# Attention masks of a two-layer graph network: words transposed by a DMA instead of TensorE

**Trace summary.** How to read it: one execution, slowest core, us unless ns; L and a number is a source line. 1 busy time by engine, 2 the same in 40 slices (tenths; PEclk the granted TensorE clock), 3 DMA queues, 4 the chain that set the end, 5 groups by cost and what they waited for, 6 DMA issues and landing times.

```text
span 412.9 us, 11989 instructions
## 1 busy us (share of the span) xinstructions
PE 388.3 (94%) x4530; PEld 378.8 (92%) x4530; DVE 361.0 (87%) x691; ACT 330.7 (80%) x609; POOL 268.7 (65%) x316
## 2 busy tenths in 40 slices
PE   4889999999999999999999999999999999999980
PEld 2788999999999999999998999999999999999970
DVE  3899889987888998988989999799899999899883
ACT  4878994958779697887978799969989797979810
POOL 5744296693968959597681218577767677685731
PEclk9899999999999999999999999999999999999995
DMA  7999949999999999999800000000000000000000
GB/s 135 103 105 105 105 31 102 104 71 98 72 100 103 75 100 79 98 89 95 71 15 2 14 15 2 10 18 2 28 2 27 2 25 0 25 0 27 2 26 17
DMA packets 39166, 21.68 MB, mean 53 GB/s; under 512 B 2128, under 2 KB 39120, under 8 KB 39120
## 3 DMA queue, kind: packets, MB, share of 16 engines
q0 software_dynamic: 33792, 16.78, 51.7%
q1 hardware_dynamic: 4240, 3.25, 2.8%
q10 hardware_dynamic: 1088, 1.05, 0.8%
HBM read 69.31 MB, written 2.10 MB: 173 GB/s over the span
## 4 chain that ended last, share of the span: by engine, by line
PE 52%; DVE 20%; issue 12%; POOL 10%; DMA 2%; ACT 1%; DVEq 0%; POOLq 0%; ACTq 0%
PE acc L1406 49%; DVE neg L957 5%; DVE split L940 3%; DVE pos L969 3%; DMA enc<-in_adj 2%; PE tb L1302 2%; DVE packs L814 1%; ACT neg L728 1%; POOL scr L400 1%; POOL scr L398 1%; POOL scr L419 1%; POOL scr L416 1%; POOL scr L403 1%; DVE scr L985 1%; POOL scr L427 1%
## 5 line engine op out<-in xcount | busy, mean ns | idle before, releaser
L1406 PE MATMUL acc<-wmov,pos 128*128 128x195 bf16 x2000 | 344.2, 248 | 4.8 <-DVE pos L969 3.6
L1406 PE MATMUL acc<-wmov,neg 128*128 128x195 bf16 x2000 | 344.1, 248 | 0.0
L728 ACT ACTIVATE neg<-srcb,dcol 128x512 int8<-128x512 f32 x512 | 300.3, 779 | 0.0
L1406 PEld LDWEIGHTS acc<-wmov,pos 128*128 128x128 fp8e5 x2000 | 196.1, 98 | 9.2 <-DVE pos L969 6.3
L1406 PEld LDWEIGHTS acc<-wmov,neg 128*128 128x128 fp8e5 x2000 | 196.0, 98 | 2.4 <-issue 1.0
L969 DVE SCALAR_TENSOR_TENSOR pos<-mask_t,neg 128x512 uint32<-128x512 uint32 x128 | 102.1, 798 | 13.1
L957 DVE SCALAR_TENSOR_TENSOR neg<-mask_t,neg 128x512 uint32<-128x512 uint32 x128 | 105.3, 822 | 3.9 <-ACT neg L728 2.0
L539 POOL DMA_DIRECT2D enc<-in_adj x64 | 49.0, 769 | 8.8 <-PE tb L1302 4.1
L398 POOL TENSOR_TENSOR scr<-scr,acol 128x260 f32<-128x260 f32 x14 | 13.3, 948 | 57.7 <-issue 43.3
L985 DVE TENSOR_REDUCE scr<-acc 128x130 f32<-128x390 f32 x60 | 32.2, 559 | 5.6 <-PE acc L1406 4.0
L381 POOL TENSOR_TENSOR split<-val,bcol 128x520 f32<-128x520 f32 x15 | 16.5, 1103 | 22.7 <-DVE scr L443 12.1
(11 more groups left out here) (156 smaller groups left out, 344.1 us busy)
## 6 DMA issues: line engine op xcount, KB each, us to landing
enc<-in_adj POOLq DMA_DIRECT2D x64, 256.0 KB, 11.3
x_chunks<-in_x ACTq DMA_DIRECT2D x4, 256.0 KB, 5.4
x_rows<-xout SPq DMA_DIRECT2D x8, 128.0 KB, 5.9
resid<-x_rows SPq DMA_DIRECT2D x8, 128.0 KB, 2.1
out<-xout SPq DMA_DIRECT2D x8, 128.0 KB, 1.7
resid<-in_a SPq DMA_DIRECT2D x1, 64.0 KB, 4.5
ablk<-in_a SPq DMA_DIRECT2D x4, 0.2 KB, 5.5
resid<-in_w SPq DMA_DIRECT2D x2, 16.0 KB, 6.4
```

The source lines that it names most:

```text
L728: ins = nc.scalar.activation(signed[:, k % SR, b // 2, :, b % 2], srcb[:, q % 2, :], ACT.Sign, bias=dcol[:, layer, c:c + 1])
L1406: ins = nc.tensor.matmul(acc[t][:, side * WP:side * WP + WC], m[:, b // 2, t * P:(t + 1) * P, b % 2], wmov[:, layer, c, side * WP:side * W ...
```

**Old kernel.**

| | before |
|---|---|
| time, median of 3 | 414.63 us (414.15 to 415.81) |
| profiled execution | 414.51 us, its span 412.9 us |
| TensorE (PE) busy | 388.3 us, 94% |
| VectorE (DVE) busy | 361.0 us, 87% |
| ScalarE (ACT) busy | 330.7 us, 80% |
| GpSimd (POOL) busy | 268.7 us, 65% |
| mean granted clock of TensorE | 0.984 |
| first masking operation of the second layer starts | 220.9 us |

**Task.**

```python
def reference(x, adj, L0_gnn_a, L1_gnn_W, L1_gnn_a):        # x 4096 x 64 float32, adj 4096 x 4096 int32 of 0 and 1
    def _L0_gnn_ref(h, adj, a):
        src, dst = h @ a[:64, 0], h @ a[64:, 0]
        e = src[:, None] + dst[None, :]
        e = jnp.where(e > 0, e, 0.01 * e)
        e = jnp.where(adj > 0, e, -9e15)
        return jax.nn.softmax(e, axis=1) @ h
    def _L1_gnn_ref(h, adj, W, a):
        Wh = h @ W
        e = (Wh @ a[:64, 0])[:, None] + (Wh @ a[64:, 0])[None, :]
        e = jnp.where(adj > 0, jax.nn.leaky_relu(e, negative_slope=0.2), -9e15)
        return jax.nn.elu(jax.nn.softmax(e, axis=1) @ Wh)
    x = _layernorm(x + _L0_gnn_ref(x, adj, L0_gnn_a), axis=-1)
    x = _layernorm(x + _L1_gnn_ref(x, adj, L1_gnn_W, L1_gnn_a), axis=-1)
    return x
```

**Change tried.** The transposes of pairs leave TensorE. VectorE packs a pair into 16-bit halves laid out for it (two operations, one for each half of the words), and SyncE issues a DMA transpose from packs straight into mask_t; the copy out of PSUM is gone. This holds for supertiles 1 to 7 and for steps 4 to 7 of supertile 0; steps 0 to 3 are still turned one by one. A pair is packed two pairs ahead of its use, and the loads are issued a pair further ahead as well. The bytes of neg and pos, and the views that read them, are laid out to match.

```diff
--- before.py
+++ after.py
@@ -28,9 +28,12 @@
 WORD = 0xFFFFFFFF
 NOT_BINARY = 0xC3C3C3C3
 NARROW = 0xC4C4C4C4
+NARROW16 = 0xC4C4
 BIT = (0x20202020, 0x04040404)
 WEAKER = 2.0 ** 7
 EPI = (13, 16)
+SINGLES = 4
+EARLY = (KB - SINGLES) // KP
 CENTRES = 1
 LEAD = 2
 LATE_LOOKS = (2, 4, 6)
@@ -80,7 +83,7 @@
 
         mask_t = sb("mask_t", [P, NQ, NU, TI * P], U32)
         enc = sb("enc", [P, NU, TI, UW], F32)
-        packs = sb("packs", [P, 2, TI, P], U32)
+        packs = sb("packs", [P, 2, TI, 2, P], U16)
         odd = sb("odd", [P, 2, TI * P], U32)
         neg = sb("neg", [P, SR, NB * ROWS], I8)
         pos = sb("pos", [P, MR, NB * ROWS], I8)
...
@@ -250,13 +254,13 @@
         encw = enc[:, :, :, :].bitcast(U32)
         mask_looks = mask_t[:, :, :, :].rearrange("p q (v h) i -> p (q v) h i", h=2)
         enc16 = enc[:, :, :, :].bitcast(BF16)
-        packs16 = packs[:, :, :, :].bitcast(BF16)
-        turned32 = tb[:, :, :, :].rearrange("p h t i -> p (h t i)").bitcast(U32)
+        pieces16 = enc[:, :, :, :].bitcast(U16).rearrange("p u t (s c h) -> p u s t h c", s=KP, h=2)
+        turned32 = tb[:, :, :, :].rearrange("p t h i -> p (t h i)").bitcast(U32)
         neg32, pos32 = neg[:, :, :].bitcast(U32), pos[:, :, :].bitcast(U32)
-        halves = dict(h=2, b=NB // 2)
-        signed = neg[:, :, :].rearrange("p r (h i b) -> p r h i b", **halves)
-        neg8 = neg[:, :, :].bitcast(E5M2).rearrange("p r (h i b) -> p r h i b", **halves)
-        pos8 = pos[:, :, :].bitcast(E5M2).rearrange("p r (h i b) -> p r h i b", **halves)
+        halves = dict(t=TI, h=2, b=NB // 2)
+        signed = neg[:, :, :].rearrange("p r (t h i b) -> p r t h i b", **halves)
+        neg8 = neg[:, :, :].bitcast(E5M2).rearrange("p r (t h i b) -> p r t h i b", **halves)
+        pos8 = pos[:, :, :].bitcast(E5M2).rearrange("p r (t h i b) -> p r t h i b", **halves)
         part = scr[:, 0, :].rearrange("p (t s c) -> p t s c", t=TI, s=2)
         num = scr[:, 1, 0:TI * FD].rearrange("p (t c) -> p t c", t=TI)
         tmp = scr[:, 1, TI * FD:2 * TI * FD].rearrange("p (t c) -> p t c", t=TI)
@@ -312,21 +316,22 @@
 
         def pairs(q, m):
 
-            return NU * (q - 1) + m + 1
-
-        def pieces(q, m):
-
-            return KB + pairs(q, m)
-
-        def next_pair(q, m):
-
-            return (q, m + 1) if m < NU - 1 else (q + 1, 0)
+            return NU * (q - 1) + m + 1 + EARLY
+
+        def flips(q, m):
+
+            return NU // 2 * (q - 1) + m // 2 + 1 + EARLY // 2
 
         def pair_ahead(layer, q, k):
 
-            if layer == 1 or k % KP or is_last(q) and k == KB - KP or is_first(q) and k < KB - KP:
+            if layer == 1 or not is_first(q) and k % KP:
                 return None
-            return next_pair(q, k // KP)
+            if is_first(q):
+                return {2: (0, 2), 4: (0, 3), 6: (1, 0), 7: (1, 1)}.get(k)
+            m = k // KP + 2
+            if is_last(q) and m >= NU:
+                return None
+            return (q, m) if m < NU else (q + 1, m - NU)
 
         def mask_at(block):
 
@@ -500,9 +505,23 @@
                 sp.wait_ge(stored, 16 * NQ)
                 sp.dma_start(resid[:, :, :].rearrange("p t d -> p (t d)"), x1_v[q]).then_inc(res_landed, 16)
 
+            def flip(q, m):
+
+                sp.wait_ge(packed, pairs(q, m))
+                apart(sp, q)
+                sp.dma_start_transpose(mask_t[:, q, m, :].bitcast(U16).rearrange("p (g i) -> p g i", i=P),
+                                       packs[:, m % 2, :, :, :].rearrange("p t h c -> p (t h c)")).then_inc(flipped[m % 2], 16)
+
             def body(layer, q):
+                if layer == 0:
+                    flip(q, 2)
+                    flip(q, 3)
+                if layer == 0 and not is_last(q):
+                    flip(q + 1, 0)
                 if before(layer, q) is not None:
                     store(*before(layer, q)[0:2])
+                if layer == 0 and not is_last(q):
+                    flip(q + 1, 1)
                 if layer == 1:
                     load_resid(q)
 
@@ -530,7 +549,7 @@
 
             def load_adj(q, u, halves=range(KP)):
 
-                if is_second(q):
+                if is_second(q) and KP * u < SINGLES:
                     pool.wait_ge(turned, KP * (u + 1))
                 elif later(q):
                     pool.wait_ge(packed, pairs(q - 1, u))
@@ -561,13 +580,16 @@
                         pool.wait_ge(proj_low, j + 1)
                 if i % KP == 1:
                     load_adj(1, i // KP)
+            load_adj(2, 0)
 
             def body(layer, q):
                 done = before(layer, q)
                 stages = {0: epilogue_sums, 1: epilogue_empty_rows, 2: epilogue_divide, 4: epilogue_norm,
                           5: epilogue_end}
 
-                loads = {0: (0,), 3: (1,), 5: (2,), 6: (3,)} if layer == 0 and not (is_first(q) or is_last(q)) else {}
+                loads = {0: (1,), 3: (2,), 5: (3,), 6: (0,)} if layer == 0 and not (is_first(q) or is_last(q)) else {}
+                if is_last(q + 1):
+                    loads.pop(6, None)
 
                 groups = {}
                 if layer == 0 and not (is_first(q) or is_second(q) or is_third(q)):
@@ -580,7 +602,7 @@
                         stages[k](pool, nc.gpsimd, *done)
                     if k >= 5:
                         for u in loads.get(k, ()):
-                            load_adj(q + 1, u)
+                            load_adj(q + 1 if u else q + 2, u)
                     for g in groups.get(k, ()):
                         multiply(pool, nc.gpsimd, 1, g)
                     if layer == 0 and k == 6 and q >= 2:
...
@@ -797,7 +820,8 @@
             def look(n, made):
 
 
-                dve.wait_ge(masked, made)
+                for done in flipped:
+                    dve.wait_ge(done, made)
 
                 dve.wait_ge(looked, n + 1)
                 nc.vector.scalar_tensor_tensor(odd[:, :, :], mask_looks[:, n, :, :], NOT_BINARY, odd[:, :, :],
@@ -808,19 +832,13 @@
                 for h in range(KP):
                     dve.wait_ge(adj_landed[m][h], 16 * (q + 1))
 
-                if not (is_second(q) and m < 2):
-                    dve.wait_ge(turned, pieces(q, m) - 2)
-                apart(dve, q)
-                nc.vector.scalar_tensor_tensor(packs[:, m % 2, :, :], encw[:, m, :, P:UW], NARROW,
-                                               encw[:, m, :, 0:P], ALU.bitwise_and, ALU.bitwise_or)\
-                    .then_inc(packed, 1)
-
-            def extract(q, m):
-
-                dve.wait_ge(turned, pieces(q, m))
-                apart(dve, q)
-                nc.vector.tensor_scalar(mask_t[:, q, m, :], turned32,
-                                        WORD, None, ALU.bitwise_and).then_inc(masked, 1)
+                if not is_first(q):
+                    dve.wait_ge(flipped[m % 2], 16 * (flips(q, m) - 1))
+                for h in range(2):
+                    apart(dve, q)
+                    ins = nc.vector.scalar_tensor_tensor(packs[:, m % 2, :, h], pieces16[:, m, 1, :, h], NARROW16,
+                                                         pieces16[:, m, 0, :, h], ALU.bitwise_and, ALU.bitwise_or)
+                ins.then_inc(packed, 1)
 
             def extract_single(k):
 
@@ -953,7 +971,10 @@
                 dve.wait_ge(signs, u + 1)
                 if layer == 0:
 
-                    dve.wait_ge(masked, k + 1 if is_first(q) else pieces(q, m))
+                    if is_first(q) and k < SINGLES:
+                        dve.wait_ge(masked, k + 1)
+                    else:
+                        dve.wait_ge(flipped[m % 2], 16 * flips(q, m))
                 nc.vector.scalar_tensor_tensor(neg32[:, k % SR, :], mask_t[:, q, m, :], BIT[bit],
                                                neg32[:, k % SR, :], ALU.bitwise_and, ALU.bitwise_and)\
                     .then_inc(negs, 1)
@@ -1112,12 +1133,10 @@
                     positive(layer, q, k)
                     if done is not None and k == SUMS:
                         sum_parts(*done, range(0, TI // 2))
-                    if layer == 0 and is_first(q) and k < KB - 1:
+                    if layer == 0 and is_first(q) and k < SINGLES - 1:
                         extract_single(k + 1)
                     if pair_ahead(layer, q, k):
                         pack(*pair_ahead(layer, q, k))
-                    elif k and pair_ahead(layer, q, k - 1):
-                        extract(*pair_ahead(layer, q, k - 1))
                     if done is not None and k == SUMS:
                         sum_parts(*done, range(TI // 2, TI))
                     if layer == 0 and is_first(q) and k < KB - 1:
...
@@ -1299,17 +1318,13 @@
                     pe.wait_ge(masked, piece)
                 for h in range(2):
                     for t in range(TI):
-                        ins = nc.tensor.transpose(tb[:, h, t, :], words[:, t, h:2 * P:2], ident16[:, :])
```

(21 more changed lines are left out.)

**After the run.** Slower: a run takes 13.9% more time than it did.

The changed kernel takes 473.17 us (472.89 to 474.30), the kernel before 415.22 us beside it: a ratio of 1.139, 95% interval 1.134 to 1.145, slower by 58 us. The profiled execution has a span of 472.6 us, before 412.9 us.

A forecast was written before the change was run, and what follows sets the result against it. TensorE was taken to bound the first layer; removing 14.1 us would give about 400.5 us. The DMA engines then become the limit and give back about 8 us: likeliest 409 us, range 399 to 436 us.

The forecast's parts named there:

- the DMA engines become a limit: First layer: 64 loads need 161 us plus 3 us of start, 30 transfers add 33 us; about 8 of 14 us given back.
- 1.1 us of full DMA engines: First layer: estimated DMA time of each 256 KB transposing transfer among the loads, 33 us in all for 30.
- 5 us, for a transfer held to the loads' rate of packets: First layer: a transfer's time at 512 packets in 2.5 us, with pieces half the size of the loads'.
- The work behind the last pack: End of first layer: the last pack stands six steps before the end, where 17.6 us lay before (203.31 to 220.9 us).
- the first layer, forecast to end at 215 us: First layer's end: 3 + 161 + 33 + 17.6 = 215 us, instead of 220.9 us before.
- a wait of a us or two: Supertile 0: likely wait for transfers, with two steps from pack to use; a 128 KB store landed in 6.4 us.
- The worst case: Each transfer holds the DMA engines 2 us, first layer ends at 242 us, kernel about 435 us; slower overall: chance 0.37.
- The 14.1 us that were to come off TensorE: First layer: 28 pair groups and 4 singles of transposes leave TensorE, 32 x 0.44 us, all on the path.

**Why the prediction was wrong.**

The prediction was 409 us with a range of 399 to 436; the kernel took 473.2 us, before 415.2. The main cause: each transposing transfer is over a thousand packets of 256 bytes, which share the DMA engines with the adjacency loads. It lands a median 11.5 us after its issue, not the 3.0 us that it takes alone, and the kernel sends it only two pairs (four steps) ahead. The kernel then runs at the pace of pack, transfer, masking, pack: four steps in 16.0 us where this was measured, 15.3 us on average, where they took 12.5. With plain copies of the same bytes in large pieces in its place, landing in 5.9 us, the kernel took 431.4 us; with copies in pieces of 256 bytes, landing in 11.2 us, 463.6 us.

The loss of the profiled execution, 59.7 us, comes apart like this. An interval is the time from VectorE's first sum of one supertile to that of the next; there are seven in the first layer.

| part | us | shown by |
|---|---|---|
| supertile 0, where transfers are sent two steps ahead | 20.9 | first sum of supertile 1: 68.9 and 48.0 us |
| supertiles 1 to 7, the loop at four steps of lead | 17.6 | seven intervals: 213.5 us, and 195.9 us with six steps of lead |
| supertiles 1 to 7, load on the DMA engines | 18.8 | the kernel before with 28 such transfers that no computing engine waits for: 193.1 us, before 174.3 |
| supertiles 1 to 7, the rest | 2.8 | 195.9 - 193.1 |
| second layer | -0.4 | 190.2 and 190.6 us |

That the loop and the load add up is read from separate runs: 17.6 us is what more lead gave back, 18.8 us what the load costs in the kernel before.

Point by point:

- **That the DMA engines become a limit was right; the size was not.** The prediction set a transfer at 1.1 us of full DMA engines (it had also worked out 5 us, for a transfer held to the loads' rate of packets). Alone it occupies them for 1.3 us. Beside the loads it costs more, by this estimate: in the kernel before with the transfers added, an interval takes 193.1 / 7 = 27.6 us, of which the loads' 2.1 MB at 104 GB/s are 20.2 us, so four transfers (and a store) share 7.4 us, at most about 1.8 us each, or 2.0 without the first interval, in which the DMA engines had gaps. That term explains 18.8 us of the loss. The work behind the last pack was sized right: it took 17.5 us (263.50 to 280.97), predicted 17.6. But the first layer, forecast to end at 215 us, ended at 281. "Advanced Engine Details and Errata" of the Trainium skill, section X-Bar Transpose (TRN2), says that transpose DMAs are as fast as regular ones and expects 350 to 400 GB/s. The last transfer here, alone, ran at about 215 GB/s. A plain copy alone ran at about 230 GB/s in pieces of the same size and at about 380 in pieces of 2 KB. So the transposing is nearly as fast as a regular transfer in like pieces, but neither reaches the rate that the section expects, and the measurement decides.
- **The step that failed outright was latency.** The prediction added up throughputs, and put latency down only as "a wait of a us or two" in supertile 0. It took that from a store of half the size, which landed in 6.4 us under load, with two steps of lead being about 6 us. The store was the wrong row for it: it is 144 packets, and the transfer of over a thousand packets landed a median 11.5 us after issue. The waits were 6.6 us for the words of steps 4 and 5 and 10.2 us for supertile 1's first. With supertile 0 given back to TensorE the kernel took 464.0 us, supertile 1 started 12.7 us earlier, and the second wait stayed, at 7.7 us.
- **The loop in supertiles 1 to 7 wasn't in the prediction at all.** With the pairs of supertiles 1 to 7 packed and sent three pairs ahead of their use, from four buffers, the same transfers took even longer to land (16.4 us), yet the kernel took 456.6 us, 16.6 less. So the loop cost time. It wasn't the whole loss: the DMA engines now ran flat out at 117 to 120 GB/s, the rate that they also reached (116 to 121) in the kernel before with the transfers added, where the masking waits for no transfer.
- **The worst case was too mild.** It charged 2 us of DMA time for a transfer and came to 435 us. That price was nearly right (1.8 to 2.0 us), and 433.6 us is what the kernel before takes with 28 such transfers that no computing engine waits for. Missing were the 38.5 us lost in supertile 0 and in the loop.
- **The 14.1 us that were to come off TensorE never reached the end.** Even with the quick copies the seven intervals took 182.1 us against 174.3 before. TensorE waited there 6.4 us for masking and 3.3 us for the sums between 104 and 210 us; before, it waited 0.5 us between 72 and 196 us. VectorE's packing as two operations takes 1.28 us where one took 0.68, and at step 0 it stands between the two halves of the sums that set acc free. The sums and the pack take 3.1 us there (130.15 to 133.24) and took 2.5 (171.86 to 174.35). That this holds TensorE up was argued from the traces; no run put the single packing back, and it stays open.

That the size of the pieces matters so much shows in the landing times. With the loads running, 256 KB land in 5.9 us as pieces of 2 KB and in 11.2 us as pieces of 256 bytes, transposed in 11.5 us: seven times the packets nearly doubled the time to land and left the bytes as they were. Why is not shown. "DMA: Bandwidth & Descriptors" of the Trainium skill, section Queues, rings and completion order, has each DMA engine go round the queues that have work, one packet at a time; a packet there is a batch, typically of 9 to 17 descriptors. The packets that the profile counts are smaller: 1040 for the 1024 pieces of a copy. The trace agrees so far as both queues move in the same stretch (10,931 packets of the loads and 10,156 of SyncE's queue from 120 to 200 us); how the turns fall within one engine was not looked at. Nor is it separated how much of the 9.5 us between the kernel with transposing transfers (473.2 us) and with copies in pieces of 256 bytes (463.6 us) is the transposing: the pieces of the copies also lay 288 bytes apart.

**What to carry to other kernels.**

Price a transfer that goes in among running loads twice: once by its share of the DMA engines, and once by the time to land under that load. Take the second from a row of the same trace with as many pieces, not just with as many bytes. Here a store of 144 packets landed in 6.4 us (1.7 us for those of the second layer, where no loads run); with that, the loop would have come to about 10 us for four steps and would have looked harmless. The transfer of 1056 packets took 11.5 us. If the engine that packs also waits for the transfer, divide pack plus landing plus use by the steps of lead; if that is more than a step takes now, the transfer sets the pace. Here moving work from TensorE to the DMA engines had no room to pay, since the loads filled them; the kernel lost 16 us with the bytes in large pieces (431.4 us against 415.3) and 49 us with them in pieces of 256 bytes (463.6 against 414.6), the other changes being the same in both.

**What the runs showed of the hardware.**

- A transposing transfer of 256 KB within SBUF is 1056 packets under 512 B. It lands 3.0 us after issue with the DMA engines free and a median of 11.5 us among loads (up to 18.1).
- The number of pieces counts for more than the bytes. Among the loads 256 KB take 5.9 us in 144 packets and 11.2 us in 1040; 128 KB stores in 144 packets took 5.9 us as well, the median of the kernel before. Without loads the first moves at about 380 GB/s, the second at about 230, and the transposing transfer at about 215.
- SyncE's instruction for a transposing transfer took 1.26 us (median; up to 6.5 us), for a plain copy in large pieces 0.49 us.
- The granted clock of TensorE fell when it stood still. In the kernel after it did nothing from 60 to 69 us, and the clock was 0.50 of full speed (1.2 of 2.4 GHz) from 63 to 72 us and full again at 75 us. From 48 to 72 us this makes 0.78, with TensorE busy 14.1 of 24 us; before, it was 1.00 in the same stretch, with 23.1 of 24 us. The weighted products took 253 ns on average, before 248.
